# Block-quantized weights made by one engine, and the gate product kept as rows and quantized beside attention

**Profiler page.** How to read it: one execution, slowest core, us unless ns; L and a number is a source line. 1 busy time by engine, 2 the same in 40 slices (tenths; PEclk the granted TensorE clock), 3 DMA queues, 4 the chain that set the end, 5 groups by cost and what they waited for, 6 DMA issues and landing times.

```text
span 2317.3 us, 27529 instructions; the slowest of 8 cores (2294.0 to 2317.3 us)
## 1 busy us (share of the span) xinstructions
PE 1968.4 (85%) x9056; PEld 686.2 (30%) x9056; DVE 1246.2 (54%) x1454; ACT 1491.4 (64%) x1587; POOL 569.1 (25%) x516
## 2 busy tenths in 40 slices
PE   4999999678887788488888889987787899999998
PEld 2443333233333333122222222221121222224443
DVE  3664966467666665366666654665666601103443
ACT  5653444233333333599999999998797999981111
POOL 0000001366666664011111120211111223114210
PEclk9999999889999999799999999999998999999999
DMA  7444111656555554233535337667677623007541
GB/s 237 137 109 78 60 60 64 201 176 184 179 173 182 182 179 157 94 120 126 179 120 190 114 106 185 179 173 201 190 199 206 191 69 110 10 10 232 163 137 59
DMA packets 184401, 331.44 MB, mean 143 GB/s; under 512 B 54466, under 2 KB 115910, under 8 KB 181960
## 3 DMA queue, kind: packets, MB, share of 16 engines
q1 hardware_dynamic: 158600, 249.71, 34.9%
q0 software_dynamic: 25664, 79.98, 12.3%
HBM read 195.13 MB, written 134.35 MB: 142 GB/s over the span
## 4 chain that ended last, share of the span: by engine, by line
ACT 29%; PE 28%; DMA 14%; SPq 9%; issue 8%; DVE 7%; POOL 4%; DVEq 0%; ACTq 0%; POOLq 0%
ACT pt L717 25%; DMA t_scr<-gin 8%; PE P L489 7%; SPq L305 7%; PE P L607 6%; PE P L550 5%; PE P L466 4%; POOL wdq L381 3%; DVE sE L866 2%; PE P L623 2%; ACT gtmp L723 2%; DMA red_scr<-nrm 2%; DMA up_scr<-eb 1%; PE P L510 1%; ACT eb L697 1%
## 5 line engine op out<-in xcount | busy, mean ns | idle before, releaser
L717 ACT ACTIVATE pt<-P,scbc 128x1024 bf16<-128x1024 f32 x1024 | 1050.3, 1361 | 44.7 <-PE P L565 44.6
L563 PE MATMUL P<-ktq 64*128 64x512 bf16 x1024 | 386.3, 377 | 143.7 <-ACT pt L717 73.6
L589 PE MATMUL P<-pt,vpair 128*128 128x512 bf16 x1024 | 403.9, 394 | 41.2 <-DVE ev L1059 40.7
L565 PE MATMUL P<-ktq 64*128 64x512 bf16 x1024 | 399.7, 390 | 0.0
L591 PE MATMUL P<-pt,vpair 128*128 128x512 bf16 x1024 | 393.3, 384 | 0.0
L550 PE MATMUL P<-x_q,wT 128*128 128x512 bf16 x1536 | 373.0, 402 | 0.0
L563 PEld LDWEIGHTS P<-ktq 64*128 64x128 bf16 x1024 | 95.1, 93 | 626.1 <-issue 626.1
L697 ACT ACTIVATE eb<-P 128x1024 f32<-128x1024 f32 x96 | 98.2, 1024 | 266.2 <-PE P L550 247.9
L373 POOL TENSOR_TENSOR rr<-wnat,sFx 128x1024 f32<-128x1024 f32 x72 | 136.9, 1902 | 377.4 <-DVE sFx L870 377.4
L550 PEld LDWEIGHTS P<-x_q,wT 128*128 128x128 bf16 x1536 | 155.4, 103 | 186.8 <-issue 39.9
L920 DVE TENSOR_REDUCE amx<-eb 128x1 f32<-128x1024 f32 x96 | 115.2, 1200 | 161.5 <-ACT eb L697 161.3
(11 more groups left out here) (112 smaller groups left out, 2303.6 us busy)
## 6 DMA issues: line engine op xcount, KB each, us to landing
up_scr<-eb SPq DMA_DIRECT2D x48, 512.0 KB, 4.5
gate_scr<-eb SPq DMA_DIRECT2D x48, 512.0 KB, 3.9
gin<-gate_scr SPq DMA_DIRECT2D x48, 512.0 KB, 4.2
t_scr<-gout SPq DMA_DIRECT2D x48, 512.0 KB, 2.8
gin<-t_scr SPq DMA_DIRECT2D x48, 512.0 KB, 4.9
gout<-up_scr SPq DMA_DIRECT2D x48, 512.0 KB, 6.3
t_scr<-gin SPq DMA_DIRECT2D x384, 64.0 KB, 4.4
t2sl<-t_scr POOLq DMA_DIRECT2D x64, 384.0 KB, 6.0
```

Of the source, the lines that this page charges most:

```text
L563: pe.matmul(sc[:, 0:QB], b[0:64, j * 128:(j + 1) * 128], b[0:64, q0:q0 + QB], start=True, stop=True, tile_position=(0, 0))
L565: pe.matmul(sc[:, QB:2 * QB], b[64:128, j * 128:(j + 1) * 128], b[64:128, q0:q0 + QB], start=True, stop=True, tile_position=(64, 0)).then_ ...
L589: pe.matmul(acc[:, 0:QB], vb[:, j, 0:128], pt[j % 4][:, 0:QB], start=(j == 0), stop=(j == NK - 1))
L717: act.activation(pt[j % 4], (P0, P1)[j % 2], AF.Exp, bias=scbc[:, 8 + pp:9 + pp], scale=0.125)._wait_ge(S_("score_pe"), g + 1) \
```

**Old kernel.**

- time, median of 3 runs: 2312.08 us (2308.8 to 2353.24)
- the profiled execution: 2318.37 us, span of its slowest core 2317.3 us
- busy: PE 1968.4, ACT 1491.4, DVE 1246.2, PEld 686.2, POOL 569.1 us
- DMA: 331.44 MB, 54466 of 184401 packets under 512 B
- 0 to 40 us: PE busy 8.40, DMA engines 0.87 busy
- 40 to 340 us: PE busy 290.58, ACT 154.24
- 680 to 800 us (up and gate): PE busy 98.43, POOL 75.93, DVE 76.70, ACT 41.30
- 1160 to 1400 us (attention): ACT busy 240.00, PE 200.19, DVE 147.33
- 1400 to 1700 us (attention): ACT busy 275.04, PE 257.54, DVE 186.23
- 2080 to 2318 us (last stage): PE busy 227.37

**Computes.**

```python
xn = layernorm(x)                                    # x: (4, 4096, 1024) bf16
s  = attention(xn, Wq, bq, Wk, bk, Wv, bv, Wo, bo)   # 16 heads of 64, rotary q and k
def act_qdq(x):                                      # scale from the max of the whole tensor
    scale = max(max(abs(x)) / 32767, 1e-12)
    return clip(round(x / scale), -32768, 32767) * scale
def lpbq_dequant(w):                                 # 4 bits, blocks of 32 along the row
    s = max(max(abs(wb), axis=-1) / 7, 1e-12)
    return clip(round(wb / s), -8, 7) * s
h    = act_qdq(xn)
up   = act_qdq(h @ lpbq_dequant(w_up).T)             # (.., 3072)
gate = act_qdq(h @ lpbq_dequant(w_gate).T)
sig  = clip(round(sigmoid(gate) * 65536), 0, 65535) / 65536
gate = act_qdq(gate * sig)
o    = act_qdq(gate * up)
y    = x + s * silu(o @ lpbq_dequant(w_down).T)
```

**Modification.**

- Weight grid: POOL scales, rounds and scales back, in place, with four input buffers and three output buffers instead of two each; DVE makes only maxima, steps and reciprocals, three tiles ahead. The order of the tiles shifts by one strip, and the transposes of the down weights with it.
- Gate work: it begins in attention block 1 instead of 0, at six tiles a block instead of four (blocks 1 to 8). The products take blocks 9 to 20; they are written to a buffer of their own and stored as full rows, one DMA a tile instead of eight. In blocks 22 to 29 they are read back as rows, quantized, and stored as bf16. The last stage reads them as four groups of 512 tokens and quantizes nothing.
- Start: four x tiles are loaded ahead of the constants; the values' weights are loaded when x tile 3 has landed, the tables and the key and query weights when eight tiles are normalised.
- In the last stage POOL no longer issues loads; the residual tiles are loaded after each output row tile is stored.

```diff
-NPB = 4
+
+GATE_AT, GATE_N = 1, 6
+PROD_AT, PROD_N = 9, 4
+OUT_AT, OUT_N = 22, 6
...
-    wnat = [at(f"wnat{i}", [128, 1024], F32, o4 + i * 4096) for i in range(2)]
-    rr = [at(f"rr{i}", [128, 1024], F32, o4 + 8192 + i * 4096) for i in range(2)]
-    wdq = [at(f"wdq{i}", [128, 1024], BF16, o4 + 16384 + i * 2048) for i in range(2)]
+    wnat = [at(f"wnat{i}", [128, 1024], F32, o4 + i * 4096) for i in range(4)]
+    wdq = [at(f"wdq{i}", [128, 1024], BF16, o4 + 16384 + i * 2048) for i in range(3)]
...
+    obf = [at(f"obf{i}", [128, PW], BF16, o3 + 16384 + i * 2048) for i in range(4)]
+    ogr = [at("ogr0", [128, NI, 512], BF16, o3), at("ogr1", [128, NI, 512], BF16, o0 + 24576)]
...
-    seq = [("g", 0), ("g", 1)]
+    seq = [("g", 0), ("g", 1), ("g", 2)]
     for k in range(NUG):
-        if k + 2 < NUG:
-            seq.append(("g", k + 2))
+        if k + 3 < NUG:
+            seq.append(("g", k + 3))
         if k % 2 == 0:
             seq.append(("d", k // 2))
+
+    down_beside = lambda k: k // 2 - 1 if k % 2 == 0 and k >= 2 else NI - 1 if k == NUG - 1 else None
...
-        for i in range(8):
+        for i in range(4):
+            load_x(i)
+        for dst, src in ((ones_sb, ones_row), (ident, identc), (rotm, rotc), (sel[:, 0:30], selc),
+                         (bqk_sb, bqk), (bv_sb, bv), (bo_sb, bo)):
+            sp.dma_start(dst, src).then_inc(S_("consts_in"), 16)
+        for i in range(4, 8):
...
+        def load_t1_up(t):
+            if t >= 4:
+                sp.wait_ge(S_("t2_made"), t - 3)
+            sp.dma_start(gin[t % 4], t1_scr[rows(t), cols(t)]).then_inc(S_(f"t1_in{t % 4}"), 16)
+            sp.dma_start(gout[t % 4], up_scr[rows(t), cols(t)]).then_inc(S_(f"up_in{t % 4}"), 16)
+
         def store_t2(t):
             sp.wait_ge(S_("t2_made"), t + 1)
-            for sub in range(8):
-                sp.dma_start(t2_scr[(t % 2) * 8 + sub, rows(t), :],
-                             gin[t % 4][:, sub * 128:(sub + 1) * 128]) \
-                    .then_inc(S_(f"t2_out{t % 4}"), 16)
+            sp.dma_start(t2_scr[rows(t), cols(t)], gtmp[t % 2]).then_inc(S_(f"t2_out{t % 2}"), 16)
+
+        def load_t2(t):
+            if t >= 4:
+                sp.wait_ge(S_("o_quant"), 2 * (t - 3))
+            sp.dma_start(gin[t % 4], t2_scr[rows(t), cols(t)]).then_inc(S_(f"t2_in{t % 4}"), 16)
...
+        def store_o(t):
+            sp.wait_ge(S_("o_quant"), 2 * (t + 1))
+            sp.dma_start(o_scr[rows(t), cols(t)], obf[t % 4]).then_inc(S_(f"o_out{t % 4}"), 16)
+
+        def load_group(tg):
+            for k in range(4):
+                sp.dma_start(ogr[tg % 2][:, 6 * k:6 * k + 6, :],
+                             o_scr[k * 768:(k + 1) * 768, tg * 512:(tg + 1) * 512]
+                             .rearrange("(c p) t -> p c t", p=128)).then_inc(S_(f"ogr_in{tg % 2}"), 16)
...
-            if ci < NB1:
-                for t in range(NPB * ci, NPB * ci + NPB):
+            if 0 <= ci - GATE_AT < NP // GATE_N:
+                for t in range(GATE_N * (ci - GATE_AT), GATE_N * (ci - GATE_AT + 1)):
                     store_t1(t)
                     if t + 4 < NP:
                         load_gate(t + 4)
-            elif ci < 2 * NB1:
-                if ci == NB1:
-                    reduce_and_spread(sp, "m4", nrm[:, 2:3], 1, 2, 11, 2, scbc[:, 6:8])
+            if 0 <= ci - PROD_AT < NP // PROD_N:
+                if ci == PROD_AT:
+                    sp.wait_ge(S_("t1_max"), NP)
                     for k in range(4):
                         sp.wait_ge(S_(f"t1_out{k}"), 16 * NP // 4)
                     for t in range(4):
                         load_t1_up(t)
-                for t in range(NPB * (ci - NB1), NPB * (ci - NB1) + NPB):
+                    reduce_and_spread(sp, "m4", nrm[:, 2:3], 1, 2, 11, 2, scbc[:, 6:8])
+                for t in range(PROD_N * (ci - PROD_AT), PROD_N * (ci - PROD_AT + 1)):
                     store_t2(t)
                     if t + 4 < NP:
                         load_t1_up(t + 4)
-            elif ci == 2 * NB1:
-                reduce_and_spread(sp, "m5", nrm[:, 3:4], 1, 3, 14, 2, scbc[:, 16:18])
-
-
+            if 0 <= ci - OUT_AT < NP // OUT_N:
+                if ci == OUT_AT:
+                    for k in range(2):
+                        sp.wait_ge(S_(f"t2_out{k}"), 16 * NP // 2)
+                    for t in range(4):
+                        load_t2(t)
+                    reduce_and_spread(sp, "m5", nrm[:, 3:4], 1, 3, 14, 2, scbc[:, 16:18])
+                for t in range(OUT_N * (ci - OUT_AT), OUT_N * (ci - OUT_AT + 1)):
+                    store_o(t)
+                    if t + 4 < NP:
+                        load_t2(t + 4)
+
+
+        for k in range(4):
+            sp.wait_ge(S_(f"o_out{k}"), 16 * NP // 4)
+        load_group(0)
         sp.wait_ge(S_("pv_done"), NBLK - NQ)
         sp.dma_start(wo_sb, woT.rearrange("(c p) e -> p c e", p=128)).then_inc(S_("wo_in"), 16)
+        for i in range(2):
+            sp.dma_start(xres[i], xb[i * 128:(i + 1) * 128, :]).then_inc(S_(f"xres_in{i}"), 16)
+        sp.wait_ge(S_("pv_done"), NBLK)
+        load_group(1)
...
+            if i in (4, 8):
+                sp.wait_ge(S_("down_pe"), i)
+                load_group(i // 4 + 1)
+            sp.wait_ge(S_("y_made"), i + 1)
...
     def pool_program():
+        pool.wait_ge(S_("x_in3"), 16)
         pool.dma_start(wvT, wqkvT[:, 2 * D:3 * D].rearrange("(c p) e -> p c e", p=128)) \
             .then_inc(S_("wv_in"), 16)
+        pool.wait_ge(S_("xn_made"), 8)
         pool.dma_start(ctab, tabc).then_inc(S_("tab_in"), 16)
...
-                pool.wait_ge(S_("dq_scaled"), q - 1)
-            pool.dma_start(wnat[q % 2], wsrc(q)).then_inc(S_(f"dq_in{q % 2}"), 16)
+            if q >= 4:
+                pool.wait_ge(S_("dq_back"), q - 3)
+            pool.dma_start(wnat[q % 4], wsrc(q)).then_inc(S_(f"dq_in{q % 4}"), 16)
 
         def scale(q):
-            if q >= 2:
-                pool.wait_ge(S_("dq_back"), q - 1)
             pool.wait_ge(S_("dq_inv"), q + 1)
-            pool.tensor_tensor(blk3(rr[q % 2], 32), blk3(wnat[q % 2], 32),
-                               sFb[q % 2].unsqueeze(2).broadcast_to((128, 32, 32)), ALU.mult) \
+            pool.tensor_tensor(blk3(wnat[q % 4], 32), blk3(wnat[q % 4], 32),
+                               sFb[q % 4].unsqueeze(2).broadcast_to((128, 32, 32)), ALU.mult) \
                 .then_inc(S_("dq_scaled"), 1)
 
         def back(q):
+            pool.tensor_scalar(wnat[q % 4], wnat[q % 4], C_RNE, C_RNE, ALU.add, ALU.subtract) \
+                ._wait_ge(S_("dq_scaled"), q + 1).then_inc(S_("dq_rounded"), 1)
             pool.wait_ge(S_("dq_rounded"), q + 1)
-            if q >= 2:
-                pool.wait_ge(S_("wtr_pe"), q - 1)
-            pool.tensor_tensor(blk3(wdq[q % 2], 32), blk3(rr[q % 2], 32),
-                               sEb[q % 2].unsqueeze(2).broadcast_to((128, 32, 32)), ALU.mult) \
+            if q >= 3:
+                pool.wait_ge(S_("wtr_pe"), q - 2)
+            pool.tensor_tensor(blk3(wdq[q % 3], 32), blk3(wnat[q % 4], 32),
+                               sEb[q % 4].unsqueeze(2).broadcast_to((128, 32, 32)), ALU.mult) \
                 .then_inc(S_("dq_back"), 1)
 
         pool.wait_ge(S_("v_pe"), NT)
-        load(0)
-        load(1)
+        for q in range(4):
+            load(q)
         scale(0)
         for q in range(NQ_W):
-            if q + 2 < NQ_W:
-                load(q + 2)
             if q + 1 < NQ_W:
                 scale(q + 1)
             back(q)
+            if q + 4 < NQ_W:
+                load(q + 4)
...
-                if h == 0 and k % 2 == 1:
-                    w_transpose(place["d", k // 2])
+                if h == 0 and down_beside(k) is not None:
+                    w_transpose(place["d", down_beside(k)])
...
-                pe.wait_ge(S_("o_quant"), 2 * (it + 1))
+                if it % 4 == 0:
+                    pe.wait_ge(S_(f"ogr_in{it // 4 % 2}"), 64 * (it // 8 + 1))
...
-                        m = pe.matmul(pd[:, f * 512:(f + 1) * 512], osl[it % 2][:, c, :],
+                        m = pe.matmul(pd[:, f * 512:(f + 1) * 512], ogr[it // 4 % 2][:, c, it % 4 * 128:(it % 4 + 1) * 128],
...
-                if ci < NP // NPB and j % 8 == 5:
-                    t = NPB * ci + j // 8
+                if 0 <= ci - GATE_AT < NP // GATE_N and j % 5 == 2 and j < 5 * GATE_N:
+                    t = GATE_N * (ci - GATE_AT) + j // 5
...
         def dq_step(q):
-            dve.wait_ge(S_(f"dq_in{q % 2}"), 16 * (q // 2 + 1))
-            if q >= 2:
...
-        def dq_round(q):
-            dve.wait_ge(S_("dq_scaled"), q + 1)
-            dve.tensor_scalar(rr[q % 2], rr[q % 2], C_RNE, C_RNE, ALU.add, ALU.subtract) \
-                .then_inc(S_("dq_rounded"), 1)
+        def dq_next(q):
+            if q + 3 < NQ_W:
+                dq_step(q + 3)
...
-            if u == NU - 6:
-                dq_step(0)
-            if u == NU - 5:
```

(164 more changed lines are left out.)

**Estimate beforehand.** It took TensorE's wait at the start, the POOL-DVE-POOL weight grid in gate/up and ScalarE's waits in attention as bounds: 12 + 68 + 23 + 35 + 2 = 140 us; 2312 - 140 = 2172 us, range 2125 to 2235.

**Outcome.** New time over old: 1.0157, so slower.

| | before | after |
|---|---|---|
| median | 2310.65 us (4 runs) | 2346.6 us (4 runs) |
| ratio, after to before | | 1.0157, 95% interval 1.0134 to 1.018 |
| profiled execution, span of its slowest core | 2318.37, 2317.3 us | 2346.94, 2345.9 us |

The kernel became 1.6% slower; 2172 us had been forecast.

What follows compares the result with a forecast made beforehand.

Steps and rivals of the forecast that it cites:

- The rounding on POOL costs 1.0 to 1.2 us: Gate/up weight grid: one-source rounding estimated between DVE's 0.68 us and POOL's 1.90 us; stage about 68 us less.
- the 5.75 of the forecast: Gate/up, POOL's cost per weight tile in us: 1.9 + 1.1 + 1.9 + 0.65 (load issue) + 0.2.
- The strongest way to the other side: POOL's rounding 3 us or more, grid 7.7 us a tile, crowded gate blocks wait: 2310 us; within 2% 0.05, slower 0.02.
- TensorE sets the pace of up and gate at 5.9 us a tile once the grid is fast enough: Gate/up: TensorE's 362 us for 61 tiles, 5.9 us each; with buffers to spare, about 68 us less.
- Attention gives 23 us at the first tanh and 35 us from DVE's late block copies: Attention: later gate work ends ScalarE's 22.6 us wait; wide stores and free input buffers give back 35 us.
- The start gives 12 us: Start: with four x tiles loaded ahead of all else, the first value product comes about 12 us earlier.
- TensorE is nearly full behind it: Start: after the first value product TensorE has little idle time, so the 12 us earlier start counts in the sum.
- The last stage gives 2 us: Final stage: TensorE sets the pace before and after the change; 2 us less.

**Why the prediction was wrong.**

The main cause: POOL's rounding instruction takes 3.63 us for a 128x1024 f32 tile, and the change puts it on the engine that every weight tile must pass. One tile then costs POOL 3.63 + 1.92 + 1.91 + 0.61 us (rounding, the two scalings, the issue of a load) and 0.8 us of gaps, 8.8 us, against 7.0 us in the kernel before, where POOL, DVE and POOL took turns. On core 0 up and gate grew by 92.9 us and ate the 73.6 us that attention and the last stage gave. With nothing but the rounding put back on DVE, buffers and order as changed, the kernel took 2168 us, 7% less than before; with the rounding left out altogether, 2130 us; with the instruction cut to one operation, 2.77 us, the kernel took 2298 us and a tile 7.9 us, 0.93 us less for an instruction 0.86 us shorter. While POOL holds the rounding, tile time follows the length of this one instruction. With the whole weight grid as before and the rest as changed, the kernel took 2252 us, so start, attention and last stage are no part of the loss. Why the instruction is slower on POOL than a multiplication of two tensors stays open. Disturbance by DVE is unlikely, since 3.63 us is both the least and the median of 72; working in place changed that multiplication only from 1.90 to 1.92 us, and the rounding was not tried into another buffer.

Point by point:

- *The rounding on POOL costs 1.0 to 1.2 us.* This is the step that failed. It was placed between DVE's 0.68 us and POOL's 1.90 us for two tensors, on the idea that one source must be cheaper than two. The trace before held no such instruction on POOL, so nothing in the profile supported an upper bound of 1.90 us. It measured 3.63 us, 2.5 us over the forecast on each of 72 tiles. POOL's gaps were undersized too, 0.8 us a tile instead of 0.2; together they make the 8.83 us that a tile took out of the 5.75 of the forecast. The term was worth -68 us and came out at +93. The Trainium skill (GPSIMD Engine Reference, section 3.1) gives about 1.03 cycles an element for up to two operations and calls about 1.8 cycles the best case of a loop; by its 1.2 GHz these are estimates of 0.9 and 1.5 us for 1024 elements. The traces disagree: one operation took 2.77 us and two took 3.63 us. The measurement decides.
- *The strongest way to the other side.* It named this very instruction, at 3 us or more, and a time of 2310 us. That half was right and came out worse, 8.83 us a tile where it had 7.7. Its other half, waits in crowded gate blocks, did not come: the exps stood 0.5 us. Its chance (slower 0.02, within 2% 0.05) was far too small for the one price in the sum without a row.
- *TensorE sets the pace of up and gate at 5.9 us a tile once the grid is fast enough.* Never reached here. With the rounding gone TensorE did set it (busy 59.6 of 60 us, POOL 52.1), at 5.1 us. The 5.9 us had counted the overlap of two groups twice (TensorE's whole busy time made 5.6 us a tile), in a stretch with gaps at a granted clock of 0.94; without gaps the clock was 1.00 (its upper level, 2.4 GHz, throughout 500 to 800 us). In the changed kernel, with larger gaps, it was 0.86 to 0.89 there.
- *Attention gives 23 us at the first tanh and 35 us from DVE's late block copies.* Right: 68.8 us on core 0 and 49 to 63 us on the others, around the 58 forecast. On core 0 the exps' idle time fell from 44.7 us to 0.6 and the 22.6 us at the first tanh went to nothing; on core 4 they had been 31.2 and 17.7 us. With the old weight grid ahead of it attention was as short (1073.3 us from first to last exp), so the gain is its own.
- *The start gives 12 us.* The first value product did come 12.9 us earlier (core 0, 20.4 us instead of 33.3), but the keys began 2.7 us later than before. "TensorE is nearly full behind it" left out that the 6 MB of tables and weights, which had passed while TensorE stood at the start, now pass beside the values' stores. ScalarE stood 15.8 us for a store that landed after 22.3 us (4.0 us is the median). Loading the 6 MB only when 24 x tiles were normalised instead of 8 moved that hole by about 60 us, left its size at 14.9 us and gave a kernel of 2345.5 us.
- *The last stage gives 2 us.* It gave 4.8.
- *The order of the loads* (each is issued behind the scaling back) was suspected once DVE was seen to stand 251.9 us for loads. It was a result, not a cause: with the same order of loads a tile took 5.77 us when DVE rounded and 5.1 us when nothing did.

The forecast number itself, 2172 us, is close to the 2168 us of the kernel with DVE's rounding, but partly by luck: the 12 us of the start never came, that chip ran the kernel before in 2323 us instead of 2312, and the stage went at 5.77 us a tile because DVE was full (59.3 of 60 us), not because TensorE was.

**What to carry to other kernels.**

Before an instruction moves to another engine, find its form on that engine in a trace, or take its unmeasured price as the main risk and give it the chance that it deserves; "one source instead of two" was no bound on POOL. In a stage in which a tile passes several engines, first free them from taking turns, then look for the engine with the longest sum for a tile. With the same operations on the same engines, more buffers, earlier steps and a new order took a tile from 6.8 to 5.77 us here; moving one more operation onto POOL took it to 8.8 us. Loads that ran in a hole at the start are not free once the hole is filled: ask which stores and in-order waits they will stand beside.

**What the runs showed of the hardware.**

- POOL's one-source arithmetic instruction (TENSOR_SCALAR) on 128x1024 f32 took 2.77 us with one operation and 3.63 with two, while its two-tensor multiplication with a broadcast step took 1.90 to 1.92. The lengths hardly vary (3.63 us at least and as median, 4.06 at most, over 72).
- DVE's TENSOR_SCALAR instructions wait while POOL computes, and small ones as well as large ones. DVE's step of 128x32 took 0.181 us each time in the kernel before. In the changed kernel its median was 0.85 us and its longest 3.48 us (shortest, median, longest in ns; before, then after):

```profile
L868 DVE TENSOR_SCALAR sE<-sE x72: 181/181/183, 392.1 to 906.0; 128x32 f32<-128x32 f32 x72
```

```profile
L880 DVE TENSOR_SCALAR sE<-sE x72: 181/848/3482, 347.9 to 995.2; 128x32 f32<-128x32 f32 x72
```

In the stretch below (timeline: start, length) it ends at 618.65 us, when POOL's instruction ends (616.70 + 1.91 = 618.61 us), while the reduction that overlaps the same instruction keeps its 1.22 us. DVE's two kinds of reduction took 1.22 and 1.17 us on average in that stage, 1.21 and 1.20 us in the kernel before:

```profile
616.43 1.22 DVE L878 TENSOR_REDUCE sE<-wnat 128x32 f32<-128x1024 f32 x1 [7.27 <-DMA wnat<-wd]
616.70 1.91 POOL L414 TENSOR_TENSOR wdq<-wnat,sE 128x1024 bf16<-128x1024 f32 x1 [0.21 <-POOL wnat L409]
617.69 0.96 DVE L880 TENSOR_SCALAR sE<-sE 128x32 f32<-128x32 f32 x1
...
618.95 1.16 DVE L926 TENSOR_REDUCE amx<-eb 128x1 f32<-128x1024 f32 x1
```

The Trainium skill (SBUF — State Buffer, Terms) says that DVE and GpSimd share a pair of ports, held for a whole instruction, and that the loser is blocked fully. The trace agrees for this step: its 0.96 us instead of 0.18 ends with POOL's instruction. So more work on POOL also costs DVE: with the rounding back on DVE and POOL busy 46 of 60 us, DVE's rounding took 1.82 us on average instead of 0.68, and DVE was full.
